# Value products that share column tiles, and focus scores in two row tiles, in a two-block transformer kernel

### What does this kernel compute?

```python
# first attention ("causal")
attn = jnp.einsum('bhqd,bhkd->bhqk', q, k) * scale
attn = jnp.where(causal, attn, -jnp.inf)
attn = _custom_softmax(attn)                  # clipped exponentials, two normalisations
out = jnp.einsum('bhqk,bhkd->bhqd', attn, v)

# second attention ("focus"), up to three iterations; the query grows by each iteration's output
def step(carry, i):
    qcur, prev, attn, cw, temp, done = carry
    qp = qcur @ lq_w.T + lq_b
    kp = k_full @ lk_w.T + lk_b
    vp = v_full @ lv_w.T + lv_b
    sq = _ln(qp, lnc_w) * tscale
    sk = _ln(kp, lnd_w)
    scores = jnp.einsum('bhqd,bhkd->bhqk', sq, sk) * inv_sqrt_e
    scores = jnp.where(in_win[None, None, None, :], scores, -jnp.inf)
    probs = jax.nn.softmax(scores, axis=-1)
    out = jnp.einsum('bhqk,bhkd->bhqd', probs, vp)
    iter_out = jnp.where(in_win[None, None, :, None], out, 0.0)
    diff = jnp.mean(jnp.abs(iter_out - prev))
    ...
```

### What does the change do?

Three things change. First, heads are paired differently: a pair has one head of the lower eight and one of the upper eight. Two heads of the same half share one column tile of 32: the values and the sum of one stand in columns 0 to 8 of its 32, those of the other in columns 16 to 24, all other columns are zero, and the products of both accumulate in the same columns. One PSUM bank then holds all 16 heads of a batch; it is copied to `o_sb` once per round, with four transposes and one normalisation. In focus the bank alternates with the batch. Second, focus scores contract 64 rows instead of 73, the lower half's heads at rows 0 to 63 and the upper half's at 64 to 127, each in its own row tile. Third, the keys are written to DRAM as eight planes, three of them repeated (`scr_x`), and loaded in two transfers of 64 rows of 4 KB instead of three of 24 rows of 8 KB; the queries are loaded in six transfers instead of one.

```diff
+OW = VW // 2
+ROWS_T = 8 * HD
+PARTS = (3, 3, 2)
+        def head(hp, u):
+            s, j = hp // 4, hp % 4
+            return H // 2 + 2 * ((j + 2) % 4) + s if u else 2 * j + s
+        def in_group(g, j):
+            return head(2 * g + j // 2, j % 2)
+        def column_tile(h):
+            return h % (H // 2) // 2
+        def spread(ap, n):
+            return bass.AP(ap.tensor, ap.offset, [list(ap.ap[0]), [2 * VW, n // 2], [VW + OW, 2], [1, HD + 1]])
-        BACK_BANK = [ps_m[:, 1, :], ps_k[:, 1, :]]
+        BACK = ps_m[:, 1, :]
+        BACK_HEADS = BACK.rearrange("p (t h w) -> p t h w", t=NT, w=OW)
...
+            def query_halves(p, landed):
+                for u in range(2):
+                    for j, n in enumerate(PARTS):
+                        low = 64 * u + 3 * HD * j
+                        sp.dma_start(q_st[p][low:low + n * HD, 0:HP, :].rearrange("r h t -> r (h t)"),
+                                     bass.AP(scr_q.tensor, p * 3 * PLANE + u * HP * T, [[H * T, n * HD], [1, HP * T]]))\
+                            .then_inc(landed, 16)
+            def key_halves(p, b, landed):
+                for u in range(2):
+                    rows_u = scr_x[b].rearrange("(r u n) -> u r n", u=2, n=HP * T)[u]
+                    sp.dma_start(k_st[p][64 * u:64 * u + ROWS_T, 0:HP, :].rearrange("r h t -> r (h t)"), rows_u)\
+                        .then_inc(landed, 16)
...
                 sp.wait_ge(sem("K_parts"), g + 1)
                 for u in range(GB):
-                    for j in range(3):
-                        sp.dma_start(key_plane(g * GB + u, j), src[:, u, j, :]).then_inc(sem("K_out"), 16)
+                    for j, n in enumerate(PARTS):
+                        sp.dma_start(scr_x[g * GB + u].rearrange("(i c t) -> c i t", c=C, t=T)[:, 3 * j:3 * j + n, :],
+                                     src[:, u, j, :].unsqueeze(1).broadcast_to([P, n, T])).then_inc(sem("K_out"), 16)
             def fast_operands(f, b, p, half):
                 sp.wait_ge(sem("fast_scores"), (f + B - 1) * HP)
                 hold()
-                key_rows(p, b, sem(f"fast_operands_in_{p}"))
+                key_halves(p, b, sem(f"fast_operands_in_{p}"))
...
-                query_rows(p, sem(f"fast_operands_in_{p}"))
+                query_halves(p, sem(f"fast_operands_in_{p}"))
...
             def pair_scores(n, p, half, hp):
...
                 bank = (ps_q, ps_k)[hp % 2]
-                for u in range(2):
-                    for t in range(NT):
-                        last = mm(bank[:, u, t * T:(t + 1) * T], k_st[p][0:ROWS_P1, hp * 2 + u, t * P:(t + 1) * P],
-                                  q_st[p][0:ROWS_P1, hp * 2 + u, :], start=True, stop=True)
+                for t in range(NT):
+                    for u in range(2):
+                        at, h = slice(64 * u, 64 * u + ROWS_T), head(hp, u) % HP
+                        last = mm(bank[:, u, t * T:(t + 1) * T], k_st[p][at, h, t * P:(t + 1) * P], q_st[p][at, h, :],
+                                  start=True, stop=True, tile_position=(64 * u, 0))
                 last.then_inc(sem("fast_scores"), 1)
             def fast_values(n, p, g):
                 pe.wait_ge(sem("fast_exp"), (n + B) * HP + (g + 1) * HG // 2 + 2)
-                pe.wait_ge(sem("fast_evac"), (n + B) * NGV + g + 1)
                 if g == 0:
+                    pe.wait_ge(sem("fast_evac"), n + B)
                     pe.wait_ge(sem("fast_v"), n + B + 1)
                 for kt in range(NT):
                     for j in range(HG):
-                        last = mm(ps_o[VW * j:VW * j + VW, g % 2, 0:T], v_st[p][:, kt, HG * g + j, :],
-                                  e_buf[g % 2][:, j, kt * T:(kt + 1) * T], start=kt == 0, stop=kt == NT - 1,
-                                  tile_position=(0, VW * j))
+                        h = in_group(g, j)
+                        at, low = VW * column_tile(h), h // (H // 2) * T
+                        last = mm(ps_o[at:at + VW, p, low:low + T], v_st[p][:, kt, h, :],
+                                  e_buf[g % 2][:, j, kt * T:(kt + 1) * T], start=g == 0 and kt == 0, stop=kt == NT - 1,
+                                  tile_position=(0, at), skip_group_check=True)
                 last.then_inc(sem("fast_values"), 1)
...
-            def evacuate_group(n, g):
...
-                dve.tensor_copy(o_sb[:, g, :], ps_o[:, g % 2, 0:T]).then_inc(sem("fast_evac"), 1)
...
+            def evacuate_heads(n, p):
...
+                dve.tensor_copy(o_sb[:, 0:2, :], ps_o[:, p, :].rearrange("p (r t) -> p r t", r=2)).then_inc(sem("fast_evac"), 1)
```

More of the change, by code:

```diff
@@ L78, in macaron_kernel, with v_heads @@
         made = {}
+        def head(hp, u):
[7 more added lines that the diff above has]
+            return bass.AP(ap.tensor, ap.offset, [list(ap.ap[0]), [2 * VW, n // 2], [VW + OW, 2], [1, HD + 1]])
+        def v_heads(p, t=None):
+            if t is None:
+                return spread(v_st[p][:, :, :, :].rearrange("p t h w -> p (t h w)"), NT * H)
+            return spread(v_st[p][:, t, :, :].rearrange("p h w -> p (h w)"), H)
         def part(c):
@@ L1235, in causal_exps, with evacuate_heads @@
                                ACT.Exp, bias=SHIFT).then_inc(sem("fast_exp"), 1)
-            def evacuate_group(n, g):
[L1238 to L1241, removed]
+            def evacuate_heads(n):
+                act.wait_ge(sem("fast_values"), n * NGV + NGV + 2)
+                act.wait_ge(sem("fast_o_t"), n + 1)
+                copy(o_sb[:, 0:2, :], ps_o[:, 0, :].rearrange("p (r t) -> p r t", r=2)).then_inc(sem("fast_evac"), 1)
             def max_exps(n):
@@ L1735, in causal_values, with sums_t @@
                 last.then_inc(sem("fast_values"), 1)
-            def sums_t(n, t, bank):
-                for g in range(NGV):
-                    last = tr(bank[:, g * P:(g + 1) * P], o_sb[:, g, t * P:(t + 1) * P])
-                last.then_inc(sem("fast_o_t"), 1)
[L1743 to L1749, removed]
+            def sums_t():
+                for t in range(NT):
+                    for r in range(2):
+                        i = t * 2 + r
+                        last = tr(BACK[:, i * P:(i + 1) * P], o_sb[:, r, t * P:(t + 1) * P])
+                last.then_inc(sem("fast_o_t"), 1)
@@ L1751, in causal_out, with causal_back @@
+            def causal_back(b):
+                pe.wait_ge(sem("fast_evac"), b + 1 + 1)
+                if not isinstance(b, int) or b >= 1:
+                    pe.wait_ge(sem("v_sums_c"), b + 1)
+                pe.wait_ge(sem("fast_o_read"), b + 1)
+                sums_t()
             def causal_out(b):
@@ L1767, in value_sums @@
                     pe.wait_ge(sem("A_x"), n)
-                v0, v1 = v_st[p][:, 0, :, 0:HD], v_st[p][:, 1, :, 0:HD]
+                v0, v1 = [v_heads(p, t)[:, :, :, 0:HD] for t in range(NT)]
                 mm(ps_m[:, 1, 0:P], behind[:, :], v0, start=True, stop=False)
@@ L1943, in back @@
                 if causal:
[L1945 to L1948, removed]
+                    v0, v1 = [v_heads(p, t)[:, :, :, 0:HD] for t in range(NT)]
+                    mm(ps_o[:, 0, 0:P], ones[:, :], v1, start=True, stop=True)
+                    mm(ps_o[:, 0, P:2 * P], ones[:, :], v0, start=True, stop=False)
+                    mm(ps_o[:, 0, P:2 * P], ones[:, :], v1, start=False, stop=True)\
                         .then_inc(sem("v_sums"), 1)
@@ L2137, in pair_scores @@
                 if hp == 0:
-                    pe.wait_ge(sem(f"fast_operands_in_{p}"), half * 64 + 64)
+                    pe.wait_ge(sem(f"fast_operands_in_{p}"), half * 128 + 128 - B // 2 * 64)
                 bank = (ps_q, ps_k)[hp % 2]
-                for u in range(2):
-                    for t in range(NT):
-                        last = mm(bank[:, u, t * T:(t + 1) * T], k_st[p][0:ROWS_P1, hp * 2 + u, t * P:(t + 1) * P],
-                                  q_st[p][0:ROWS_P1, hp * 2 + u, :], start=True, stop=True)
+                for t in range(NT):
+                    for u in range(2):
+                        at, h = slice(64 * u, 64 * u + ROWS_T), head(hp, u) % HP
+                        last = mm(bank[:, u, t * T:(t + 1) * T], k_st[p][at, h, t * P:(t + 1) * P], q_st[p][at, h, :],
+                                  start=True, stop=True, tile_position=(64 * u, 0))
                 last.then_inc(sem("fast_scores"), 1)
@@ L2152, in fast_values, with back_tokens @@
                     for j in range(HG):
-                        last = mm(ps_o[VW * j:VW * j + VW, g % 2, 0:T], v_st[p][:, kt, HG * g + j, :],
-                                  e_buf[g % 2][:, j, kt * T:(kt + 1) * T], start=kt == 0, stop=kt == NT - 1,
-                                  tile_position=(0, VW * j))
-                last.then_inc(sem("fast_values"), 1)
[L2158 to L2169, removed]
+                        h = in_group(g, j)
+                        at, low = VW * column_tile(h), h // (H // 2) * T
```

(56 more changed lines are left out.)

119 lines of the change are left out of this document (51 added, 68 removed).

### What did one profiled run look like?

How to read it: one execution, slowest core, us unless ns; L and a number is a source line. 1 busy time by engine, 2 the same in 40 slices (tenths; PEclk the granted TensorE clock), 3 DMA queues, 4 the chain that set the end, 5 groups by cost and what they waited for, 6 DMA issues and landing times. The chain is left out here.

```text
span 1456.2 us, 36645 instructions
## 1 busy us (share of the span) xinstructions
PE 1306.4 (90%) x11651; PEld 920.2 (63%) x11651; DVE 1009.1 (69%) x3275; ACT 869.7 (60%) x1613; POOL 529.0 (36%) x818
## 2 busy tenths in 40 slices
PE   3699989989859999999999998999899998899998
PEld 2566766666636787776555555665555555577876
DVE  3688898898737873787677666767767666587444
ACT  3477777777524444434677777877677676333453
POOL 6366666665320320412233333343322321012444
PEclk9799999999969999999999999999999999899999
DMA  5322322322121012103445454555444442001332
GB/s 137 95 75 58 86 69 61 86 77 67 34 78 55 16 48 79 37 14 82 120 126 126 126 130 117 132 137 130 115 115 113 120 120 65 2 16 44 100 108 80
DMA packets 81070, 123.64 MB, mean 85 GB/s; under 512 B 10124, under 2 KB 64676, under 8 KB 71722
## 3 DMA queue, kind: packets, MB, share of 16 engines
q1 hardware_dynamic: 77866, 115.71, 30.7%
q0 software_dynamic: 3072, 6.30, 1.5%
HBM read 88.28 MB, written 33.56 MB: 84 GB/s over the span
## 5 line engine op out<-in xcount | busy, mean ns | idle before, releaser
L1417 ACT ACTIVATE e_buf<-ps_q 128x1024 f32<-128x1024 f32 x192 | 196.8, 1025 | 105.0 <-PE ps_q L2142 103.3
L2153 PE MATMUL ps_o<-e_buf,v_st 128*32 128x256 f32 x3072 | 209.5, 391 | 5.0 <-POOL v_st L1022 4.2
L1417 ACT ACTIVATE e_buf<-ps_k 128x1024 f32<-128x1024 f32 x192 | 196.0, 1021 | 19.6 <-PE ps_k L2142 19.5
L2003 PEld LDWEIGHTS ps_o<-w,e_buf 128*128 128x128 f32 x1280 | 152.2, 193 | 13.1 <-issue 12.0
L2003 PE MATMUL ps_o<-w,e_buf 128*128 128x128 f32 x1280 | 158.5, 277 | 0.0
L2591 DVE TENSOR_REDUCE mx<-ps_q 128x3 f32<-128x384 f32 x256 | 130.1, 548 | 27.4 <-PE ps_q L1707 26.8
L2142 PE MATMUL ps_q<-q_st,k_st 73*128 73x256 bf16 x768 | 118.5, 277 | 16.4 <-DMA q_st<-scr_q 13.2
L1234 ACT ACTIVATE e_buf<-ps_k 128x768 f32<-128x768 f32 x128 | 103.3, 807 | 47.3 <-PE ps_k L1718 45.4
L2153 PEld LDWEIGHTS ps_o<-e_buf,v_st 128*32 128x32 f32 x3072 | 81.3, 110 | 75.9 <-issue 36.8
L2142 PEld LDWEIGHTS ps_q<-q_st,k_st 73*128 73x128 bf16 x768 | 61.2, 98 | 96.8 <-issue 47.4
L3116 DVE COPY o_sb<-ps_o 128x256 f32<-128x256 f32 x192 | 80.0, 418 | 59.6 <-PE ps_o L2153 55.9
(11 more groups left out here) (403 smaller groups left out, 3063.5 us busy)
## 6 DMA issues: line engine op xcount, KB each, us to landing
q_st<-scr_q SPq DMA_DIRECT2D x64, 576.0 KB
k_st<-scr_k SPq DMA_DIRECT2D x192, 192.0 KB
scr_q<-parts SPq DMA_DIRECT2D x64, 192.0 KB, 2.9
scr_k<-parts SPq DMA_DIRECT2D x72, 64.0 KB
slots_in<-heads_out SPq DMA_DIRECT2D x3, 1536.0 KB
slots_out<-heads_out SPq DMA_DIRECT2D x18, 256.0 KB, 2.0
heads_out<-slots_in SPq DMA_DIRECT2D x15, 256.0 KB
out_dram<-x SPq DMA_DIRECT2D x8, 256.0 KB
```

The source lines that it names most:

```text
L1417: act.activation(e_buf[g % 2][:, hp * 2 % HG:hp * 2 % HG + 2, :], (ps_q, ps_k)[hp % 2][:, :, :], ACT.Exp).then_inc(sem("fast_exp"), 1)
L2003: last = mm(ps_o[:, e % 2, t * P:(t + 1) * P], h_sb[e % 2][:, f, t * P:(t + 1) * P], w2[:, e * NF + f, :], start=f == 0, stop=f == NF - 1)
L2153: last = mm(ps_o[VW * j:VW * j + VW, g % 2, 0:T], v_st[p][:, kt, HG * g + j, :], e_buf[g % 2][:, j, kt * T:(kt + 1) * T], start=kt == 0, s ...
```

### How fast was the old version?

| What | Before |
|---|---|
| median of three runs (range) | 1532.26 us (1530.88 to 1533.78) |
| span of the profiled execution (its own time is not recorded) | 1456.2 us |
| busy: TensorE, VectorE, ScalarE, GpSimd | 1306.4, 1009.1, 869.7, 529.0 us |
| 146 to 218 us (causal rounds), busy of 72.0: TensorE, VectorE, ScalarE | 65.6, 64.4, 54.1 us |
| 946 to 1019 us (focus rounds), busy of 73.0: TensorE, VectorE, ScalarE | 69.4, 49.9, 58.1 us |
| 946 to 1019 us, DMA busy share, GB/s | 0.54, 135 |
| one of the two small activations on the way of a focus query | 0.23 us |
| granted TensorE clock, mean of the span | 0.968 |

### Did it help?

Run time went down by 4.6%.

The changed kernel takes 1461.80 us (median; 1459.31 to 1463.39) against 1531.57 us (1529.37 to 1533.78): a ratio of 0.9541, interval 0.9523 to 0.9559, or 70 us less.

What follows compares the result with a forecast made beforehand. TensorE was taken to pace focus rounds, with ScalarE's exponentials and the query operands' chain close behind. Savings of 38 us in focus and 5 us in causal rounds gave 1532 - 43 = 1489 us, range 1460 to 1520.

Steps and rivals of the forecast that it cites:

- TensorE busy nearly throughout, ScalarE's exponentials of 8.2 us a round the floor under it: Focus rounds of 10.2 us: TensorE sets the pace before the change; ScalarE's eight exponentials take 8.2 us a round.
- 1.6 us of score products saved per round, TensorE then at 7.5 us: Focus rounds: 1.6 us counted of up to 2.5 us from side-by-side score products; TensorE then needs about 7.5 us.
- The query load already ends the round: Focus rounds: query load issued at 1014.6; the next-but-one batch's scores wait for it until 1020.34.
- Six loads that land about as late after their start as the one: Focus query operands: six smaller transfers should land about as late after their start as the one large transfer.
- A chain that starts up to 1 us earlier: Focus query operands: split, write-out and load start up to 1 us earlier, as VectorE reaches change sum and copies sooner.
- 0.8 us less a round, in 48 rounds: Focus: a round of 9.4 us instead of 10.2; 0.8 us x 48 = 38 us saved.
- 5 us in the causal rounds: 16 causal rounds: four transposes and three evacuations less give perhaps 0.3 us each, 5 us together.
- The rival, a slower kernel because six loads issued one after another land 1.5 to 2 us later than the one: Focus: later query loads lengthen a round by more than 1 us, to about 1575 us; chance of slower 0.12.

### Why the direction was right and the gain larger than forecast

The forecast was 1489 us, 43 us less; measured were 1461.8 us, 70 us less.

The main cause is the focus stage: its 48 rounds, one per batch in three iterations of 16, took 557.6 us in the kernel before, profiled again, and 490.9 us in the changed one. It divides, in one order of undoing: with shared column tiles, one evacuation and four transposes alone (the value part) it is 530.5 us (27 us less); with the new layout and transfers of keys and queries as well, and TensorE's work padded to what it was (six score products for four), 504.6 us (26 us less); without the padding, 490.9 us (14 us less, TensorE's time saved by products side by side). By iteration the value part gave 9.2, 2.7 and 15.3 us, the layout and transfers 2.5, 17.1 and 6.3, TensorE's time 6.3, 4.8 and 2.5. Other orders divide it otherwise, since the parts lift each other's limits: the row tiles and transfers alone gave 28 us, the value part on top of them 39. The padding matches TensorE's work in sum (9.23 against 9.25 us a round), not in every place. Each stage is one trace: the first trace of the kernel before has 553.0 us, 170.7 of them in the second iteration, where the value part alone has 174.6, and the measured times with the value part alone run from 1504.5 to 1517.1 us, so a few microseconds either way are not shown.

- **TensorE busy nearly throughout, ScalarE's exponentials of 8.2 us a round the floor under it.** The first holds (69.4 of 73.0 us in the focus rounds before). The floor was not reached: a round of the changed kernel is 9.1 us on the mean in the second iteration, and ScalarE still waits 0.24 us before an exponential where it waited 0.56.
- **1.6 us of score products saved per round, TensorE then at 7.5 us.** Too much. Products do run two at a time (0.100 us each, 0.156 before), but work of another shape after the four products of a pair (a quad) starts about 0.1 us later than another quad would, and work ahead of such a quad holds TensorE longer: four full-array products 0.65 us, where they took 0.44 ahead of products of 73 rows. In one round of the second iteration TensorE's work is about 8.35 us (8.88 less 0.34 of waiting for the load and 0.19 for an exponential, both from start times) against 9.25 with the value part alone: the quads take 1.35 us less and the work between them 0.45 us more, 0.9 us saved. The Trainium skill's page "TensorEngine Tiling (Array Packing)", section Key Properties, states that changing the tiling mode drains TensorE; the trace agrees, with 0.32 us for a quad before other work and 0.23 before another quad.
- **The query load already ends the round.** Right in the second iteration, where TensorE waits for it before the first scores, before and after the change. In the third iteration of the kernel before no round did.
- **Six loads that land about as late after their start as the one.** This step failed. Their last packet ends 4.1 us after the first issue, where that of the one load ended after 4.7 to 4.8, and the scores begin after 5.2 us instead of 5.6 to 6.0, although six issues take 2.34 us and one took 0.81. The part ahead of it, from the write's issue to the load's, was not expected to move and fell from 2.7 to 2.9 us to 2.2. Since this loop spans two rounds, half of both, 0.5 to 0.75 us, is gained in every round that ends on the load; with the value part alone such rounds stayed at 10.6 us.
- **A chain that starts up to 1 us earlier.** The transposes of the normalised query come 1.3 to 1.6 us sooner after the first scores (8.0 to 8.3 us before, 6.7 after), because the work ahead of them on TensorE is shorter; the split begins only 0.2 us sooner after them.
- **0.8 us less a round, in 48 rounds.** Mis-sized: 62 to 67 us are 1.3 to 1.4 us a round. The 10.2 us that the sum began with is a round of the second iteration; the mean over the stage was 11.5 us (553.0/48). In the third iteration the value part alone took rounds from 11.7 to 10.4 us: TensorE had waited there for the normalisation of the first half before the second group of transposes, and again before the output's. The forecast priced those transposes at 0.6 us of work and left the waits behind them out. In the first iteration the value part removed the wait for the first half's normalisation too (8 waits, 4.0 us in a stretch of 135 us); what else gave that iteration's 18 to 20 us was not traced to single waits.
- **5 us in the causal rounds.** They end at 395.5 us instead of 397.1 and 397.4: about 2 us.
- **The rival, a slower kernel because six loads issued one after another land 1.5 to 2 us later than the one**, did not come about; they land sooner.

What in the new transfers makes them shorter can be read from the packets in the traces, but no run changed it by itself. The write of the queries, which the change leaves alone, ends 0.57 to 0.75 us behind the load of the keys in all 38 rounds of three traces with the old layout, and the new key load ends about 1.1 us sooner after its issue, so the write is held no longer in 10 of 12 rounds. The packets of a key load run for 2.55 us on the mean where they ran for 3.7 to 3.9; 512 KB instead of 576 would by itself make 3.4 us of 3.8, an estimate from the sizes. The Trainium skill's "DMA: Bandwidth & Descriptors", section "Why a DMA increments its semaphore by 16 and not by 1", states that a transfer uses the largest number of engines, up to 16, that divides the slowest dimension of both its sides. By that rule, as an estimate, the key transfers of 24 rows use 12 engines and those of 64 rows 16; the traces agree, with 12 packets in flight for 59 to 62% of the time that the old key load moved, and 16 as the commonest number with the new one. The queries' six loads move for as long as the one did (3.2 us and 3.1 to 3.2) and gain by starting sooner: the first of the six issues takes 0.30 us, the single one took 0.81.

### What carries over to other kernels?

Where an engine is busy nearly throughout, look for the loop through DRAM that ends just behind it: its period is a limit too, and a change to how operands lie in memory moves it, here (26 us) by more than the product time that the layout was changed for (14 us), in the order of undoing above. A transfer that the change leaves alone, here the write of the queries, ended sooner when the one in flight beside it did. Size a gain per stage on rounds of every kind in it, since one iteration waited for loads, another for a normalisation. An experiment that pads an engine back to its old time has to be checked against that engine's measured work per round: with every score product made twice it overshot by 0.84 us.

### What was not expected of the hardware?

- Products of 64 rows in two row tiles started 3 ns apart, two and two (medians 0, 3, 119, 123 ns after the first). Written with both products of one tile before both of the other they started at 0, 7, 119, 126 ns, and four took 0.40 us instead of 0.39.
- How long four row-tiled products hold TensorE depends on what follows: 0.31 us before the two query transposes (936.05 to 936.36), 0.23 us before four more such products. With products of 73 rows it was 0.44 us before either, and 0.53 before value products.
- Six query loads of 64 to 96 KB, issued over 2.34 us, ended sooner after the first issue (last packet 4.1 us) than one of 576 KB issued in 0.81 us (4.7 to 4.8 us).
- A write of 192 KB ended 0.57 to 0.75 us behind the key load in flight beside it in 38 of 38 rounds, and took 1.71 to 1.73 us in 10 of 12 rounds where that load ended early enough.
